# A GpSimd memset behind each row transfer of the first expert layer, and gate projections with SiLU moved one step ahead

### Which function is being tuned?

```python
# end of the Mamba layer
y = y + x_main * D_param
y = y * silu(z)                       # z: second half of xn @ in_proj_w
out = res_scale * (y @ out_proj_w) + residual
# first mixture: 14 routed experts, 2 of them per token, and 2 shared ones
gates = softmax(xf @ router_w)
top_v, top_i = top_k(gates, 2)
masked = zeros.at[rows, top_i].set(top_v) / (sum + EPS)
_ffn(xn, rw, W1, W2) = silu((xn * rsqrt(mean(xn*xn) + RMS_EPS) * rw) @ W1) @ W2
out = einsum(routed experts, masked) + shared experts
```

### What does the change do?

GpSimd clears 256 fp32 elements in each of 128 partitions of a slice of `gl0` that nothing reads, behind each of the 64 sends and the 64 gathers of the first expert layer, and waits for each memset to end. And the projections of z with their SiLU come one step earlier: both of step 0 ahead of the loop, and those of the next step at the end of each step, on TensorE and on ScalarE.

```diff
@@ gpsimd
+            def rest():
+
+                link(nc.gpsimd.memset(gl0[:, 7, 0:NT // 2, :], 0.0))
+
             def send(k, tiles):
                 for t in tiles:
                     for q in range(2):
                         pool.indirect_dma_start(
                             out=xs, out_offset=bass.IndirectOffsetOnAxis(ap=slot[:, q, t:t + 1], axis=0),
                             in_=hx[:, t, :], in_offset=None).then_inc(mo[k]["sent"], 16)
+                        if k == 0:
+                            rest()
@@ scalar
+            for b in range(2):
+                silu_z(b)
             for G in range(NGR + 1):
                 now = range(2 * G, 2 * G + 2) if G < NGR else ()
                 past = range(2 * G - 2, 2 * G) if G else ()
-                for b in now[0:1]:
-                    silu_z(b)
+                after = range(2 * G + 2, 2 * G + 4) if G + 1 < NGR else ()
                 for b in past:
                     scale_rows(b)
-                for b in now[1:2]:
-                    silu_z(b)
                 for b in past:
                     take_columns(b)
                 for b in now:
                     copy_gated(b)
+                for b in after:
+                    silu_z(b)
@@ tensor
+            for b in range(2):
+                project_z(b)
             for G in range(NGR + 1):
                 now = range(2 * G, 2 * G + 2) if G < NGR else ()
                 past = range(2 * G - 2, 2 * G) if G else ()
-                for r in range(2):
-                    for b in now[r:r + 1]:
-                        project_z(b)
-                    for b in past[r:r + 1]:
-                        columns_of(b)
+                after = range(2 * G + 2, 2 * G + 4) if G + 1 < NGR else ()
+                for b in past:
+                    columns_of(b)
                 for b in now[0:1]:
                     channel_major(b)
...
                 for b in now[1:2]:
                     project_y(b)
+                for b in after:
+                    project_z(b)
```

### What did one profiled run look like?

The page is one execution under the profiler, slowest core; times in us unless marked ns, Lnnn a source line. Parts: engine busy times, 40 slices in busy tenths (PEclk is TensorE's granted clock), DMA queues, the critical chain, the costliest instruction groups (busy, mean ns, idle before and its releaser), DMA issues.

```text
span 1331.0 us, 16284 instructions
## 1 busy us (share of the span) xinstructions
PE 909.5 (68%) x4749; PEld 669.8 (50%) x4749; DVE 916.9 (69%) x1673; ACT 705.3 (53%) x1344; POOL 745.9 (56%) x550
## 2 busy tenths in 40 slices
PE   2996777787887786756999951199863807999200
PEld 1652566565666665645777740045532605777100
DVE  7216799999999994565777768758757705888222
ACT  1347888888879882334888840044322504666100
POOL 1121799999999983477445277500002775555476
PEclk9995799999999987886999985599866958999655
DMA  3000867666857750012477421100001113554222
GB/s 98 7 10 17 240 183 221 180 215 168 237 166 224 176 135 17 27 47 75 134 205 198 125 64 50 32 1 1 0 0 54 50 51 118 167 167 127 70 77 75
DMA packets 137976, 140.08 MB, mean 105 GB/s; under 512 B 15419, under 2 KB 97317, under 8 KB 137893
## 3 DMA queue, kind: packets, MB, share of 16 engines
q1 hardware_dynamic: 128884, 122.18, 32.5%
q0 software_dynamic: 8192, 16.79, 4.3%
q10 hardware_dynamic: 816, 0.11, 0.1%
HBM read 76.65 MB, written 62.39 MB: 104 GB/s over the span
## 4 chain that ended last, share of the span: by engine, by line
PE 38%; POOL 20%; DVE 19%; issue 11%; ACT 9%; DMA 2%; DVEq 1%; SPq 0%; POOLq 0%; ACTq 0%; PEldq 0%
POOL big L645 9%; PE ps L1701 6%; DVE arena L1189 6%; PE ps L1703 5%; PE ps L1702 5%; POOL xs L624 5%; POOL arena L603 4%; PE ps L1792 2%; ACT arena L796 2%; PE ps L1762 2%; PE ps L1992 2%; PE ps L1951 2%; ACT arena L786 2%; DVE h_lo L1521 2%; PE ps L1800 1%
## 5 line engine op out<-in xcount | busy, mean ns | idle before, releaser
L603 POOL TENSOR_TENSOR arena<-arena 128x1024 f32<-128x1024 f32 x128 | 298.9, 2362 | 33.0 <-DVE arena L1189 31.6
L1189 DVE TENSOR_TENSOR_SCAN arena<-arena,ps 128x1024 f32<-128x1024 f32 x128 | 284.9, 2271 | 20.7 <-PE ps L1792 11.3
L624 POOL DMA_INDIRECT xs<-hx,slot x128 | 127.7, 998 | 237.3 <-DVEq L1429 165.9
L645 POOL DMA_INDIRECT big<-ys,back x128 | 124.5, 973 | 69.2 <-issue 38.4
L1762 PE MATMUL ps<-ident,arena 128*128 128x128 f32 x1088 | 147.9, 286 | 20.0 <-POOL arena L603 17.1
L796 ACT ACTIVATE arena<-arena,bT 128x256 f32<-128x256 f32 x344 | 145.5, 494 | 0.0
L1762 PEld LDWEIGHTS ps<-ident,arena 128*128 128x128 f32 x1088 | 129.9, 149 | 28.1 <-POOL arena L603 24.1
L1792 PE MATMUL ps<-ident,arena 128*128 128x128 f32 x688 | 101.7, 295 | 52.8 <-DVE arena L1189 38.6
L1792 PEld LDWEIGHTS ps<-ident,arena 128*128 128x128 f32 x688 | 80.7, 150 | 95.4 <-ACT arena L796 78.3
L785 ACT ACTIVATE arena<-softplus_dt,Aneg 128x512 f32<-128x512 f32 x128 | 91.8, 717 | 38.7 <-DVE arena L1189 38.7
L618 POOL CAST wb_hi<-w_raw 128x512 fp32r<-128x512 f32 (+1 forms) x52 | 37.9, 730 | 117.6 <-PE ps L1703 117.6
(11 more groups left out here) (307 smaller groups left out, 2183.6 us busy)
## 6 DMA issues: line engine op xcount, KB each, us to landing
xs<-zero SPq DMA_DIRECT2D x16, 2304.0 KB, 10.8
arena<-bc_rows SPq DMA_DIRECT2D x64, 512.0 KB, 5.4
x_blk<-xs SPq DMA_DIRECT2D x52, 256.0 KB, 2.8
ys<-tail SPq DMA_DIRECT2D x52, 256.0 KB, 2.6
w_raw<-in_L_ffn_w SPq DMA_DIRECT2D x58, 128.0 KB, 2.3
w_raw<-in_L_ffn_Wg SPq DMA_DIRECT2D x23, 128.0 KB, 2.3
w_raw<-in_L_ffn_Wu SPq DMA_DIRECT2D x23, 128.0 KB, 2.3
w_raw<-in_L_ffn_Wd SPq DMA_DIRECT2D x23, 128.0 KB, 2.6
```

The costliest lines, as they stand in the source:

```text
L603: nc.gpsimd.tensor_tensor(hc[M % 3], h[N % 3], row.unsqueeze(1).to_broadcast([P, NG, L]), ALU.mult)\
L624: pool.indirect_dma_start(out=xs, out_offset=bass.IndirectOffsetOnAxis(ap=slot[:, q, t:t + 1], axis=0), in_=hx[:, t, :], in_offset=None).t ...
L645: pool.indirect_dma_start(out=yg[:, b, t, q, :], out_offset=None, in_=ys[0:NBLK[k] * R, :], in_offset=bass.IndirectOffsetOnAxis(ap=back[:, ...
L1189: nc.vector.tensor_tensor_scan(h[N % 3].rearrange("p g t -> p (g t)"), dA[N % 2].rearrange("p g t -> p (g t)"), ps[N % 2][:, :, :].rearran ...
```

### What were the times without the change?

| | |
|---|---|
| time, median of 3 | 1332.82 us (1329.98 to 1335.59) |
| time of the profiled execution | 1332.78 us |
| its span on the core | 1331.0 us |
| TensorE busy | 909.5 us, 68% |
| VectorE busy | 916.9 us, 69% |
| ScalarE busy | 705.3 us, 53% |
| GpSimd busy | 745.9 us, 56% |
| sends of rows, L624 (both layers) | 128 of 998 ns mean, 127.7 us |
| gathers of rows, L645 (both layers) | 128 of 973 ns mean, 124.5 us |
| chain that ended last | GpSimd 20% of the span, L645 alone 9%, L624 5% |

### What was predicted before the run?

The prediction took GpSimd's row transfers to bound the kernel where the change acts. Gathers +51 us, sends +47 us and projections -3 us summed to +95 us, less a little slack: 1422 us, range 1372 to 1440.

### What happened to the run time?

Slower: a run takes 2.5% more time than it did.

The kernel with both changes takes 1366.3 us (median, 1361.59 to 1373.17) against 1334.8 us of the kernel before, timed beside it. That is 31.5 us slower by the medians; the recorded ratio, which is not the quotient of the two medians, is 1.025, with a 95% interval of 1.0227 to 1.0273. The forecast was 1422 us with a range from 1372 us: the direction was right, the size almost three times too large.

The account below looks back on a forecast made before the run.

Parts of the forecast that it names:

- the price of the wait: GpSimd's sends and gathers: a transfer behind an awaited memset needs about 0.8 us of issue, so a period of 2.06 us.
- The rival: GpSimd's transfers: issue stays at 0.3 us behind a wait, period grows about 0.4 us, some 1380 us; no chance given.
- the memset's length and start: GpSimd behind each transfer: a memset of 256 elements takes about 0.3 us and begins at once.
- both runs of transfers are on the path: First expert layer: gathers add 51 us, all on the chain; sends add 47 us, nearly all of it counting.
- the earlier projections: Steps ahead of the sends: z's second projection, 3.23 us, leaves three steps' chain; only the first step's 2.5 us counts.
- The strongest way to no slowdown: GpSimd's transfers: memset fits the 0.30 us issue, periods stay 1.26 us, about 1328 us; faster 0.04, within 0.5% 0.04.

### Why the prediction had the direction right and the size wrong

**The main cause.** GpSimd issues 64 sends and 64 gathers back to back, and both runs are on the path that sets the end. A memset of 256 elements behind each takes 0.33 us of GpSimd, and the gap in front of the next transfer goes from 0.30 to 0.28 us: 0.31 us more a transfer, 128 times, 40 us (worked out). With the memsets alone the kernel took 1370.6 us against 1331.8 us, 38.8 us more. With the memsets shortened to 16 elements, and the earlier projections, it took 1341.5 us, 25 us below the whole change.

**The step that failed: the price of the wait.** The prediction put a period at 0.96 + 0.3 + about 0.8 us, so 0.8 us more for each of 128 transfers. The 0.8 us came from the 0.75 us of issue ahead of the first gather, read as what any transfer pays that is held by a wait. That row shows a wait for a store by DMA, and the first gather still pays 0.76 us after the change, once. A transfer held by GpSimd's own memset starts 0.28 us behind it. A store is not needed for the longer gap: in the kernel before, three sends for which GpSimd stood waiting began 0.78 to 0.97 us behind the end of the VectorE instruction that released them. The term is thus 0.31 us instead of 0.8 us, and 0.5 us too much, 128 times, is 63 us. With 0.31 us in the prediction's own sum, the terms are +20 us for the gathers, +20 us for the sends and -3 us for the projections: +37 us, against 31.5 us measured. The sends took 15.8 us of that 20 us: two waits for VectorE between groups of sends, 1.20 and 1.48 us before, went away, and the first expert block followed the last send 1.8 us sooner. What these longer gaps consist of was not tried.

**The rival was nearer.** The prediction named the case in which the issue stays at 0.3 us behind a wait, which is what happened, but priced it at 0.4 us more a transfer and 1380 us. Its own terms, 0.96 + 0.3 + 0.3, give 0.3 us more.

**Right: the memset's length and start.** Worked out by length from one of 448 elements in 0.47 us, about 0.3 us; measured 0.33 us, and it begins at once behind the transfer.

**Right: both runs of transfers are on the path.** With the memsets alone the sends held the first expert block back by 16.0 us, and the gathers took 18.9 us longer. In the whole change TensorE stood idle for 17.10 us ahead of the block, where it had no idle time before.

**Not named: the clock behind that idle time.** The first expert block begins with transposes at half the clock (1.12 us instead of 0.60 us). From the first block to the first gather the kernel with the memsets alone took 130.5 us against 128.3 us, 2 us more; the kernel with the projections alone, in which TensorE does not stand still there, took 128.4 us, and the four kernels in which it stands still for 7 to 17 us took 129.7 to 130.9 us.

**About right in size, not in mechanism: the earlier projections.** Only the first step was to count, for about 3 us. Alone they made the kernel 5.3 us faster (the interval of the ratio is 0.9946 to 0.9977), and the kernels with and without them under the memsets differ by about as much, with ratios of 1.025 and 1.0287 whose intervals overlap a little. But the first step gained almost nothing in three of the four profiles that have the earlier projections: the clock of TensorE was at half in the matmuls behind the place that the projection had left, logits and output projection took 3.43 and 3.76 us instead of 1.86 and 2.03 us, and the first send came 0.2 us earlier. In the profile of the whole change the clock was back sooner and it came 4.1 us earlier. What shows of the 5.3 us in the profile of the projections alone is 2.5 us up to the first expert block, nearly all of it behind the first send: the two waits of 1.20 and 1.48 us between groups of sends are gone, and the block follows the last send 1.0 us sooner. The rest shows in code that the change leaves alone. From the last gather to the first send of the second expert layer that profile took 164.3 us, the one of the kernel before 168.6 us, and the granted clock of TensorE over 30 us there was 0.71 against 0.61. The six profiles lie between 164.3 and 170.7 us in this stage, so whether the change or chance set its clock is not shown.

**The strongest way to no slowdown** that the prediction named had the memset hidden in the 0.30 us of issue between two transfers. It is not hidden. With the wait for the memset moved to one transfer later the gap shrinks to 0.17 us, so 0.13 us of 0.33 us are won back, and the kernel, earlier projections included, took 1354.7 us, still 22.9 us slower than before.

### What carries over to other kernels?

A small instruction put between DMA issues on GpSimd costs about its own length each time where the issues set the end, when it is waited for: multiply it by the number of issues, 0.31 us times 128 here. Before a gap at one wait is charged to another, look at what released it: a wait for a store or for VectorE in which GpSimd stood still (0.75 to 0.97 us) and a wait for the engine's own last instruction (0.28 us) are two prices. And work taken off the critical path of TensorE need not give its length back: in three of four profiles here the work behind it ran at half the clock instead.

### What did the runs show of the hardware?

- An indirect DMA occupied GpSimd for 0.96 us, and the next one began 0.30 us behind it, 0.28 us behind an awaited memset, 0.17 us behind one that was not awaited. The wait alone is worth about 0.11 us.
- An indirect DMA for which GpSimd stood waiting began 0.75 us behind the release by a store's DMA, and 0.78 to 0.97 us behind the end of the VectorE instruction that released it.
- Memsets of 16, 256 and 448 fp32 elements a partition took 0.12, 0.33 and 0.47 us on GpSimd.
- The same matmuls of the router and the output projection took 1.86 and 2.03 us where a projection of 3.62 us had run ahead of them at a granted clock of 0.50, and 3.43 and 3.76 us without it in three of four profiles; in the fourth, with the same idle times ahead, the clock was back at 1.00 by then, and they took 2.09 and 2.03 us.
